# Two shared blocks behind the second and fourth routed unit, lists every six half steps, Sign counts on ScalarE, tables in larger pieces

## The chip, the cores and the metric

One core of a Trainium2 chip (trn2) runs the kernel. The metric is the device time of one execution in microseconds. The engines are TensorE (PE in rows), VectorE (DVE), ScalarE (ACT), GpSimd (POOL) and SyncE (SP), which here only issues transfers. Each engine works through its own queue in order and waits on semaphores.

## What is computed

Two sequences of 2048 rows with 128 channels, 4096 rows in all. `mod` comes from a small product of a condition and gives shifts, scales and gates. The attention is a causal mean. The feed-forward part is a mixture of experts in which a global top-k over all experts and rows picks 8192 pairs, beside a shared expert that every row passes:

```
h = layernorm(x) * (1 + ca) + sa
x = x + ga * causal_mean(h)
xf = (layernorm(x) * (1 + cb) + sb).reshape(4096, 128)
scores = softmax(xf @ gate_weight.T).T                # 8 experts x 4096 rows
vals, idx = top_k(scores.reshape(-1), 8192)
gate = zeros(8, 4096).at[idx // 4096, idx % 4096].add(vals)
y = gelu(xf @ W1[e] + b1[e]) @ W2[e] + b2[e]          # W1 128x512, W2 512x128
out = sum over e of gate[e] * y[e] + gelu(xf @ Ws1 + bs1) @ Ws2 + bs2
x = x + gb * out
```

## The kernel before

**Stages.** Rows stand in 8 blocks of 512 (`NB`). First come both layernorms, the causal mean and the logits of all blocks; the rows go to a table in HBM (`rows_scratch`) on the way. Then a program of steps runs, written out in Python and the same for all engines: step s issues one `up` product (128x512) on TensorE, two steps later (`LAG`) the matching `down` product, with gelu between them on ScalarE. Four steps (`NC`) make a job of 512 rows. The first 8 jobs are the shared expert's blocks (steps 0 to 31), the next 17 are routed units v = 0 to 16 (`NMAIN`), two to an expert. The last four of them (from `LONG1`) stand alone with six steps each.

**Half steps.** Each step has two half steps. In those of the steps 1 to 15 VectorE and TensorE search the top-k threshold bit by bit. Then the lists follow: list v holds the 512 rows that unit v works on. For each, VectorE makes a mask (`idx_mask`, tile HM), TensorE multiplies it (`idx_mm`, eight small matmuls into the bank R and LG; the list's product below), VectorE counts in it (`idx_count`: four passes GJ with an accumulated sum, and small operations up to IDXB). `MASK_AT` places lists 1 to 8 four half steps apart, from step 20 on; lists 9 to 16 come one to a unit, mask at its step 0, product at step 1, count at step 3. Bank R is not given to the next list before this one is read (`v_gread`).

**Routed unit.** GpSimd gathers its 512 rows by four indirect transfers (`gather`, tile XG), TensorE turns them (`xt`), ScalarE copies them (`copy_x`), `up`, gelu, `down`, ScalarE adds the bias (`ye`), TensorE turns back (`yt`, bank R1b), VectorE forms the gate rows GBR and multiplies (`yo`, tile YO, a ring of four, `YR`), and GpSimd scatters by four indirect transfers (`scatter`). For a shared block `finish_shared` (ScalarE), `close` (TensorE, turns into the same bank R1b) and `close` (VectorE, adds to X2) do this.

**Tables.** Two units of one expert never hit a row twice, so units 2e and 2e+1 (e = 0 to 3) scatter without adding into the cleared table e (`sums_scratch`, 2 MB). SyncE loads a table back in pieces of one block (`load_sums`) into four slots (`TBR`): four from step 3 of unit 2e+4 on, once both scatters have landed, the other four each when a slot has been added. VectorE adds them (`add_sums`) in steps 1 and 2 of unit 2e+5. After table 3 SyncE stores X2 to the output (`store_base`), and only then do units 8 to 16 scatter into the output with adding, each pair waiting for the pair before to land.

**GpSimd's queue.** All gathers of lists 0 to 8 (`gathered(-1)` = 36 transfers), scatter 0, two gathers, scatter 1, two gathers and so on to scatter 7, then the 18 gathers that are left, then scatters 8 to 16. The tables are cleared by 16 transfers of 512 KB from ZERO (`clear`), of which 5 stand between the stores of the rows.

## Time and profile before

| | |
|---|---|
| three runs, us | 329.12, 333.8, 334.08 (median 333.8) |
| the profiled execution | 329.44, its span 327.5 |
| busy: PE, DVE, ACT, POOL | 79%, 55%, 43%, 58% of the span |
| mean granted TensorE clock | 0.925 |
| chain that ended last, by engine | PE 45%, POOL 16%, DMA 14%, DVE 9%, issue 8% |
| POOL in the chain, line 1146 (scatter with adding) | 14% |

Times in rows are us from the span's start. A busy share is an average over stages with different limits, so it does not say what a stage waits for; the waits and the chain do. The granted clock is given as a share of TensorE's full 2.4 GHz.

### The profile page before, as it was taken

The page shows a single profiled execution, that of the slowest core. Times are in us where ns is not written, and L with a number is a line of the kernel's source. Part 1 is how long each engine was busy: PE and PEld are TensorE (multiplying, and loading weights), DVE is VectorE, ACT ScalarE, POOL GpSimd, SP SyncE. Part 2 cuts the span into 40 slices and gives each one's busy share as a digit, 9 for nine tenths or more (in the row PEclk, how much of TensorE's full clock was granted, in tenths as well). Part 3 has the DMA queues.
Part 4 walks back from the last instruction along what each step waited for, and adds up shares of the span by engine and source line. Part 5 has one row for each costly group of instructions (what it writes and reads, how often), then busy time and mean ns, then how long its engine had stood idle before and what let it go on. Part 6 is the DMA issues. An engine that isn't in the chain of part 4 may idle for free.

```text
span 327.5 us, 4202 instructions
## 1 busy us (share of the span) xinstructions
PE 259.1 (79%) x1033; PEld 138.2 (42%) x1033; DVE 179.1 (55%) x790; ACT 139.9 (43%) x238; POOL 191.3 (58%) x242
## 2 busy tenths in 40 slices
PE   5889777999999998999999695999998888800000
PEld 1757765343355454545454342444444334600000
DVE  1899865767757776577657769476722321110000
ACT  3668987344353434344444342344544433500000
POOL 5567862000017777777674673577768686858660
PEclk9999997999999999999999999699999999965555
DMA  7912780139998222223165381676984233423320
GB/s 203 335 45 75 189 215 8 32 78 253 72 399 296 60 56 60 56 58 114 43 230 174 104 276 58 209 217 180 362 227 39 25 33 26 39 32 34 31 25 8
DMA packets 31840, 40.72 MB, mean 124 GB/s; under 512 B 7992, under 2 KB 18047, under 8 KB 31808
## 3 DMA queue, kind: packets, MB, share of 16 engines
q1 hardware_dynamic: 23298, 31.10, 32.9%
q0 software_dynamic: 8384, 9.23, 16.0%
q8 instruction: 11, 0.18, 0.3%
q14 instruction: 21, 0.17, 0.2%
q10 hardware_dynamic: 126, 0.04, 0.1%
HBM read 22.62 MB, written 17.73 MB: 123 GB/s over the span
## 4 chain that ended last, share of the span: by engine, by line
PE 45%; POOL 16%; DMA 14%; DVE 9%; issue 8%; ACT 2%; SPq 1%; POOLq 1%; DVEq 0%
POOL out_dram L1146 14%; PE U L1290 9%; PE Y L1332 8%; DMA INV<-sums_scratch 7%; PE Y L1336 7%; PE U L1297 7%; DMA out_dram<-YO,IDXB 4%; PE R1b L1179 3%; PE R L1179 2%; PE Y L1221 2%; PE R L1429 2%; DMA out_dram<-X 2%; DVE X L775 1%; PE LG L1242 1%; DVE ST L598 1%
## 5 line engine op out<-in xcount | busy, mean ns | idle before, releaser
L1121 POOL DMA_INDIRECT R<-rows_scratch,IDXB x68 | 66.8, 983 | 60.1 <-DVE IDXB L923 39.7
L502 ACT ACTIVATE HF<-U,COL 128x512 f32<-128x512 f32 x96 | 65.8, 687 | 78.4 <-PE U L1297 44.8
L1146 POOL DMA_INDIRECT out_dram<-YO,IDXB x36 | 56.3, 1564 | 22.9 <-DMA out_dram<-YO,IDXB 12.4
L1297 PE MATMUL U<-XT,XW 128*128 128x512 f32 x128 | 66.2, 605 | 2.9 <-issue 2.9
L1336 PE MATMUL Y<-HF,XW 128*128 128x512 f32 x128 | 65.9, 607 | 0.0
L1134 POOL DMA_INDIRECT sums_scratch<-YO,IDXB x32 | 32.7, 1023 | 22.7 <-DVE YO L967 14.5
L967 DVE SCALAR_TENSOR_TENSOR YO<-R1b,R,GBR 128x128 f32<-128x128 f32 x64 | 18.0, 344 | 48.4 <-PE R1b L1179 17.9
L1290 PE MATMUL U<-H2F,WS 128*128 128x512 f32 x64 | 35.1, 631 | 0.0
L1297 PEld LDWEIGHTS U<-XT,XW 128*128 128x128 f32 x128 | 22.9, 192 | 27.1 <-issue 23.2
L1332 PE MATMUL Y<-HF,WS 128*128 128x512 f32 x64 | 33.8, 610 | 0.0
L1336 PEld LDWEIGHTS Y<-HF,XW 128*128 128x128 f32 x128 | 23.0, 195 | 19.6 <-issue 19.6
L775 DVE TENSOR_TENSOR X<-INV,X 128x512 f32<-128x512 f32 x32 | 21.2, 689 | 9.6 <-DMA INV<-sums_scratch 8.8
L531 ACT ACTIVATE YE<-Y,COL 128x512 f32<-128x512 f32 x16 | 11.0, 687 | 21.5 <-PE Y L1336 21.5
L947 DVE SCALAR_TENSOR_TENSOR GBR<-DIF,R,GBC 128x128 f32<-128x128 f32 x68 | 19.4, 345 | 0.6
L523 ACT ACTIVATE XT<-R 128x512 f32<-128x512 f32 x17 | 10.1, 597 | 21.2 <-PE R L1179 21.2
L907 DVE TENSOR_SCALAR_CACHE_REDUCE GJ<-R,UC 128x128 f32<-128x128 f32 x51 | 17.8, 348 | 1.2
L741 DVE TENSOR_SCALAR_CACHE_REDUCE TK<-SCT,TI 128x256 f32<-128x256 f32 x30 | 14.4, 479 | 1.1
L1179 PEld LDWEIGHTS R1b<-CST,YE 128*128 128x128 f32 x68 | 7.6, 145 | 17.2 <-ACT YE L531 15.3
L1179 PE MATMUL R1b<-CST,YE 128*128 128x128 f32 x68 | 11.6, 295 | 4.0 <-ACT YE L531 3.1
L1332 PEld LDWEIGHTS Y<-HF,WS 128*128 128x128 f32 x64 | 10.8, 189 | 7.9 <-issue 7.8
L1429 PEld LDWEIGHTS R<-DQ,HM 128*128 128x128 f16 x96 | 6.4, 97 | 14.1 <-DVE HM L882 8.8
L1179 PEld LDWEIGHTS R<-CST,R 128*128 128x128 f32 x72 | 8.8, 141 | 7.9 <-issue 6.6
(216 smaller groups left out, 367.1 us busy)
## 6 DMA issues: line engine op xcount, KB each, us to landing
sums_scratch<-ZERO SPq DMA_DIRECT2D x16, 512.0 KB, 9.1
INV<-sums_scratch SPq DMA_DIRECT2D x32, 256.0 KB, 3.9
XW<-in_wx_dram SPq DMA_DIRECT2D x10, 512.0 KB, 5.1
XW<-in_L_attn_x_dram SPq DMA_DIRECT2D x8, 256.0 KB, 7.2
rows_scratch<-HT SPq DMA_DIRECT2D x8, 256.0 KB, 3.8
out_dram<-X SPq DMA_DIRECT2D x8, 256.0 KB, 4.9
R<-rows_scratch,IDXB POOLq DMA_INDIRECT x68, 2.7
INV<-in_inv_dram SPq DMA_DIRECT2D x3, 256.0 KB, 7.1
```

The costliest lines, as they stand in the source:

```text
L502: eng.activation(HF[:, g % RING, :], UB[g % 2][:, :], ACT.Gelu_apprx_tanh, bias=B1[:, at:at + 1]).then_inc(M["a_gelu"], 1)
L775: eng.tensor_tensor(X2[:, b, :], TB[:, b % TBR, :], X2[:, b, :], ALU.add).then_inc(M["v_add"], 1)
L947: m = eng.scalar_tensor_tensor(GBR[:, t, :], DIF[:, :], XG[:, r, t, D + E:ROW], GBC[:, 0, :], ALU.mult, ALU.add)
L967: m = eng.scalar_tensor_tensor(YO[:, v % YR, t, :], RB[1][:, t * P:(t + 1) * P], gate, GBR[:, t, :], ALU.mult, ALU.mult)
L1121: eng.indirect_dma_start(XG[:, v % XR, s, :], None, rows_dram, bass.IndirectOffsetOnAxis(ap=IDXB[:, v, s:s + 1], axis=0)).then_inc(M[f"ld_ ...
L1134: eng.indirect_dma_start(sums[v // 2], bass.IndirectOffsetOnAxis(ap=IDXB[:, v, s:s + 1], axis=0), YO[:, v % YR, s, :], None).then_inc(M[f" ...
L1146: eng.indirect_dma_start(out, bass.IndirectOffsetOnAxis(ap=IDXB[:, v, s:s + 1], axis=0), YO[:, v % YR, s, :], None, compute_op=ALU.add).th ...
L1179: m = eng.transpose(bank[:, t * P:(t + 1) * P], src(t), IDENT)
L1290: eng.matmul(bank[:, :], WS[:, c * P:(c + 1) * P], H2F[:, u * BLK:(u + 1) * BLK], start=True, stop=True).then_inc(M["pe_up"], 1)
L1297: eng.matmul(bank[:, :], weights(v, 0, c, 0), XT[:, v % 2, :], start=True, stop=True).then_inc(M["pe_up"], 1)
L1332: eng.matmul(bank[:, :], shared_down(g), HF[:, g % RING, :], start=c == 0, stop=c == NC - 1).then_inc(M["pe_dn"], 1)
L1336: eng.matmul(bank[:, :], weights(v, 0, c, 1), HF[:, g % RING, :], start=c == 0, stop=c == NC - 1).then_inc(M["pe_dn"], 1)
```

## The change

- **Order of jobs.** `JOBS` puts shared blocks 0 to 5 first, then routed units 0 and 1, shared block 6, units 2 and 3, shared block 7, units 4 to 16. Unit 0 starts at step 24 instead of 32, unit 4 at step 48 as before. The closes of blocks 4 to 7 move (`CLOSE_AT`); `close` and `yt` share bank R1b in the order in which they come (`free_turned`).
- **Lists.** All lists 1 to 16 are placed six half steps apart, from step 20 on: mask, product one half step later, finish three half steps later. The overflow's operations move into half steps too (`K_OVER`).
- **Counting.** For all lists but list 0, ScalarE takes the four passes (`idx_signs`: Sign of place minus value, summed), and VectorE finishes (`idx_finish`, six small operations).
- **Tables.** Pieces of two blocks (512 KB, 4 KB to a partition) in two slots; X2 is stored in the same pieces. Clearing takes 8 transfers of 1 MB from a zeroed stretch of R1 (`CLEAR`, 8 KB to a partition), memset by GpSimd early on; list 5's gather, which overwrites it, waits for the clears.
- GpSimd's queue keeps its order.

Unit indices in waits become job indices throughout (`UJ`, `SJ`); those lines are left out.

```
-TBR = 4
+TBR = 2
+PAIR = 2 * BLK
+NP = NB // 2
...
 ALONE = NMAIN - 4
-LONG1 = UNIT1 + NC * (ALONE - 1)
-NSTEP = LONG1 + (NC + LAG) * (NMAIN - ALONE + 1)
+JOBS = ([(0, b) for b in range(NB - 2)] + [(1, 0), (1, 1), (0, NB - 2), (1, 2), (1, 3), (0, NB - 1)]
+        + [(1, v) for v in range(4, NU)])
+SJ = [JOBS.index((0, b)) for b in range(NB)]
+UJ = [JOBS.index((1, v)) for v in range(NU)]
+FIRST = NC * UJ[0]
+JLONG = UJ[ALONE - 1]
+JMAIN = UJ[NMAIN - 1] + 1
+LONG1 = NC * JLONG
+NSTEP = LONG1 + (NC + LAG) * (JMAIN - JLONG)
...
 K_MASK, K_TIE, K_CUM, K_DQ, K_IDX = 0, 1, 2, 5, 6
-MASK_AT = {K_IDX - 2 + 4 * v: v for v in range(1, AHEAD)}
-EXTRA = 2
+MASK_AT = {K_IDX + 2 + 6 * (v - 1): v for v in range(1, NMAIN)}
+EXTRA = 10
+K_OVER = K_IDX + 2 + 6 * (EXTRA - 1) + 3
...
-CLOSE_AT = {21: 0, 23: 1, 25: 2, 27: 3, 29: 4, 31: 5, 33: 6, 35: 7}
+CLOSE_AT = {21: 0, 23: 1, 25: 2, 27: 3, 28: 4, 29: 5, NC * SJ[6] + 7: 6, NC * SJ[7] + 7: 7}
...
+def job_step(s):
+
+    if s < LONG1:
+        return s // NC, s % NC
+    return JLONG + (s - LONG1) // (NC + LAG), (s - LONG1) % (NC + LAG)
...
+def left(j):
+
+    return JOBS[j - 1][1] if 0 < j <= JLONG and JOBS[j - 1][0] else -1
...
-        TB = INV
+        TB = INV[:, :, :].rearrange("p (k t) c -> p k (t c)", k=TBR)
...
+        CLEAR = R1[:, 3 * PAIR:5 * PAIR]
...
             def clear(i):
-                e, q = i // NT, i % NT
-                n = NB * NT // NT
-                eng.dma_start(by_partition(sums[e])[:, q * n:(q + 1) * n, :].rearrange("p (a t) c -> p a (t c)", t=NT),
-                              ZERO[:, :].unsqueeze(1).to_broadcast([P, n // NT, BLK])).then_inc(M["st_tz"], 16)
-
-            def load_sums(e, b):
-                if b == 0:
+                e, q = i // 2, i % 2
+                n = NB * NT // 2
+                eng.wait_ge(M["g_clear"], 1)
+                eng.dma_start(by_partition(sums[e])[:, q * n:(q + 1) * n, :],
+                              CLEAR.rearrange("p (t c) -> p t c", c=D)).then_inc(M["st_tz"], 16)
+
+            def load_sums(e, q):
+                if q == 0:
                     for v in (2 * e, 2 * e + 1):
                         eng.wait_ge(M[f"st_sc{v % YR}"], 64 * (v // YR + 1))
-                if NB * e + b >= TBR:
-                    eng.wait_ge(M["v_add"], NB * e + b - TBR + 1)
+                if NP * e + q >= TBR:
+                    eng.wait_ge(M["v_add"], NP * e + q - TBR + 1)
                 else:
                     eng.wait_ge(M["v_ct"], NB)
-                eng.dma_start(TB[:, b % TBR, :].rearrange("p (t c) -> p t c", t=NT),
-                              by_partition(sums[e])[:, b * NT:(b + 1) * NT, :]).then_inc(M[f"ld_tb{b % TBR}"], 16)
-
-            def store_base(b):
-                eng.wait_ge(M["v_add"], NB * (NTAB - 1) + b + 1)
-                eng.dma_start(by_partition(out)[:, b * NT:(b + 1) * NT, :],
-                              X2[:, b, :].rearrange("p (t c) -> p t c", t=NT)).then_inc(M["st_out"], 16)
+                eng.dma_start(TB[:, q % TBR, :].rearrange("p (t c) -> p t c", c=D),
+                              by_partition(sums[e])[:, 2 * q * NT:2 * (q + 1) * NT, :]).then_inc(M[f"ld_tb{q % TBR}"], 16)
+
+            def store_base(q):
+                eng.wait_ge(M["v_add"], NP * (NTAB - 1) + q + 1)
+                eng.dma_start(by_partition(out)[:, 2 * q * NT:2 * (q + 1) * NT, :],
+                              X2[:, 2 * q:2 * q + 2, :].rearrange("p b (t c) -> p (b t) c",
...
-            for i in range(NB - 3, NTAB * NT):
+            for i in range(NB - 3, 2 * NTAB):
...
+            def idx_signs(v):
+
+                eng.wait_ge(M["pe_idx"], v + 1)
+                eng.wait_ge(M["v_idx"], listed(v, 0) - 1)
+                for s in range(NT):
+                    i = NT * (v if v < NS else v - NS) + s
+                    at = RB[2][:, s * (P + 1):s * (P + 1) + P] if s < NT - 1 else LG[:, 0:P]
+                    eng.activation(GJA[:, :], at, ACT.Sign, bias=SIGH[:, i:i + 1], scale=-1.0,
+                                   accum_out=CNB[:, 0, s:s + 1]).then_inc(M["a_cnt"], 1)
+                    eng.wait_ge(M["a_cnt"], NT * (v - 1) + s + 1)
...
-                if c == 2 and 0 < v < ALONE:
-                    ye(v - 1)
+                j, c = job_step(s)
+                if c == 2 and left(j) >= 0:
+                    ye(left(j))
+                if 2 * s - H0 - 2 in MASK_AT:
+                    idx_signs(MASK_AT[2 * s - H0 - 2])
...
-            def add_sums(e, b):
-                eng.wait_ge(M[f"ld_tb{b % TBR}"], 16 * (NB // TBR * e + b // TBR + 1))
+            def add_sums(e, q):
+                eng.wait_ge(M[f"ld_tb{q % TBR}"], 16 * (NP // TBR * e + q // TBR + 1))
                 if e:
-                    eng.wait_ge(M["v_add"], NB * (e - 1) + b + 1)
+                    eng.wait_ge(M["v_add"], NP * (e - 1) + q + 1)
                 else:
-                    eng.wait_ge(M["v_out"], b + 1)
-                eng.tensor_tensor(X2[:, b, :], TB[:, b % TBR, :], X2[:, b, :], ALU.add).then_inc(M["v_add"], 1)
+                    eng.wait_ge(M["v_out"], 2 * q + 2)
+                at = X2[:, 2 * q:2 * q + 2, :].rearrange("p b s -> p (b s)")
+                eng.tensor_tensor(at, TB[:, q % TBR, :], at, ALU.add).then_inc(M["v_add"], 1)
...
-                elif k - 2 in MASK_AT:
-                    idx_count(MASK_AT[k - 2])
+                elif k - 3 in MASK_AT:
+                    idx_finish(MASK_AT[k - 3])
+                if k == K_OVER - 4:
+                    overflow()
+                elif k == K_OVER + 2:
+                    starts()
...
+            def idx_finish(v):
+
+                bank, mid = RB[2], NT - 1
+                c0, c1, c2, c3 = (CNB[:, i, :] for i in range(4))
+                tiles = bank[:, 0:mid * (P + 1)].rearrange("p (s q) -> p s q", s=mid)[:, :, P]
+                eng.wait_ge(M["pe_idx"], v + 1)
+                eng.wait_ge(M["v_idx"], listed(v, 0) - 1)
+                eng.wait_ge(M["a_cnt"], NT * v)
+                n = step("v_ix", eng.tensor_tensor(c2[:, 0:mid], PADM[:, 0:mid], tiles, ALU.subtract))
+                n = step("v_ix", eng.tensor_tensor(c2[:, mid:NT], PADM[:, mid:NT], LG[:, P:P + 1], ALU.subtract))
+                eng.scalar_tensor_tensor(c1[:, 0:mid], c0[:, 0:mid], float(NB * NT // 2), tiles,
+                                         ALU.mult, ALU.add).then_inc(M["v_gread"], 1)
+                eng.scalar_tensor_tensor(c1[:, mid:NT], c0[:, mid:NT], float(NB * NT // 2), LG[:, P:P + 1],
+                                         ALU.mult, ALU.add).then_inc(M["v_gread"], 1)
+                eng.wait_ge(M["v_ix"], n)
+                n = step("v_ix", eng.scalar_tensor_tensor(c3, c0, float(P), c2, ALU.is_ge, ALU.mult))
+                eng.wait_ge(M["v_ix"], n)
+                eng.wait_ge(M["v_gread"], 2 * v + 2)
+                eng.scalar_tensor_tensor(IDXB[:, v, :], c1, float(P * NB * NT // 2), c3, ALU.add,
+                                         ALU.add).then_inc(M["v_idx"], 1)
...
-                    if c == 0:
-                        if v >= 1 and v + AHEAD - 1 < NMAIN:
-                            idx_mask(v + AHEAD - 1)
-                    elif c == 1:
-                        if v == EXTRA:
-                            overflow()
-                        elif v == EXTRA + 1:
-                            starts()
-                        elif v == NS - 2:
-                            biases(NS)
+                    if c == 1 and v == NS - 2:
+                        biases(NS)
                     elif c == NC + LAG - 1:
                         yo(v)
-                    elif c == 3:
-                        if 0 < v < ALONE:
-                            yo(v - 1)
-                        if v >= 1 and v + AHEAD - 1 < NMAIN:
-                            idx_count(v + AHEAD - 1)
+                j, c = job_step(s)
+                if c == 3 and left(j) >= 0:
+                    yo(left(j))
...
+            eng.memset(CLEAR, 0.0).then_inc(M["g_clear"], 1)
...
+                    if v == 3 * PAIR // (NT * ROW):
+                        eng.wait_ge(M["st_tz"], 16 * 2 * NTAB)
...
+                elif k == K_OVER:
+                    overflow()
...
-                if s == UNIT1 - 1:
+                if s == FIRST - 1:
                     xt(0)
                 v, c = unit_step(s)
+                j, c = job_step(s)
+                if c == 2 and left(j) >= 0:
+                    yt(left(j))
+                g = on_step(s - LAG)
+                if g is not None and JOBS[g // NC][0]:
+                    down(g)
                 if v >= 0:
-                    if c == 0 and v == EXTRA + 1:
-                        overflow()
-                    if c == 1 and v >= 1 and v + AHEAD - 1 < NMAIN:
-                        idx_mm(v + AHEAD - 1)
```

TensorE, from list 1's product on (L1429 before, L1490 after; U is an `up`, Y a `down`, L1179 or L1234 four transposes: R1b<-CST,TMP a close, R<-CST,R an `xt`). Before:

```order
L1429 MATMUL LG<-DQ,HM 128x129 x2
L1290 MATMUL U<-H2F,WS 128x512
L1332 MATMUL Y<-HF,WS 128x512
L1179 MATMUL R1b<-CST,TMP 128x128 x4
L1290 MATMUL U<-H2F,WS 128x512
L1332 MATMUL Y<-HF,WS 128x512
L1429 MATMUL R<-DQ,HM 128x129 x6
```

After:

```order
L1490 MATMUL LG<-DQ,HM 128x129 x2
L1346 MATMUL U<-H2F,WS 128x512
L1386 MATMUL Y<-HF,WS 128x512
L1234 MATMUL R1b<-CST,TMP 128x128 x4
L1346 MATMUL U<-H2F,WS 128x512
L1386 MATMUL Y<-HF,WS 128x512
L1346 MATMUL U<-H2F,WS 128x512
L1386 MATMUL Y<-HF,WS 128x512
L1234 MATMUL R1b<-CST,TMP 128x128 x4
L1490 MATMUL R<-DQ,HM 128x129 x6
L1490 MATMUL LG<-DQ,HM 128x129 x2
L1234 MATMUL R<-CST,R 128x128 x4
```

A list's product now has three steps before it instead of two, and the first `xt` follows list 2's product, where before it came after list 6's.

VectorE around the adds of table 0 (L775 before, L813 after; L947 or L1009 with L967 or L1029 is `yo` of unit 4; HM is a mask). Before:

```order
L882 TENSOR_SCALAR HM<-IC,STC 128x512 x2
L775 TENSOR_TENSOR X<-INV,X 128x512 x8
L947 SCALAR_TENSOR_TENSOR GBR<-DIF,R,GBC 128x128 x4
L967 SCALAR_TENSOR_TENSOR YO<-R1b,R,GBR 128x128 x4
L897 TENSOR_TENSOR CNB<-PADM,R 128x3
```

After:

```order
L924 TENSOR_SCALAR HM<-IC,STC 128x512 x2
L813 TENSOR_TENSOR X<-INV,X 128x1024 x2
L974 TENSOR_TENSOR CNB<-PADM,R 128x3
L975 TENSOR_TENSOR CNB<-PADM,LG 128x1
L976 SCALAR_TENSOR_TENSOR CNB<-CNB,R 128x3
L978 SCALAR_TENSOR_TENSOR CNB<-CNB,LG 128x1
L981 SCALAR_TENSOR_TENSOR CNB<-CNB 128x4
L984 SCALAR_TENSOR_TENSOR IDXB<-CNB 128x4
L813 TENSOR_TENSOR X<-INV,X 128x1024 x2
L1009 SCALAR_TENSOR_TENSOR GBR<-DIF,R,GBC 128x128 x4
L1029 SCALAR_TENSOR_TENSOR YO<-R1b,R,GBR 128x128 x4
L924 TENSOR_SCALAR HM<-IC,STC 128x512 x2
```

Before, mask 13 stands ahead of the adds and mask 14 behind them, YO 4 and the count of list 13. Now mask 12 stands ahead, list 12 is finished between the two halves, and mask 13 comes right behind YO 4.

## Rows read from the trace of the kernel before

**Rows 1.** Chain that ended last: start us, us, what (three of its last pieces).

```profile
226.69 2.45 DVE X L775 x4
...
229.16 4.28 DMA INV<-sums_scratch
...
234.79 5.76 DMA out_dram<-X
```

**Rows 2.** Timeline of POOL: start, us, engine, line, operation [idle before it <-releaser].

```profile
97.28 1.23 POOL L1121 DMA_INDIRECT R<-rows_scratch,IDXB  x1 [39.69 <-DVE IDXB L923]
...
142.88 1.00 POOL L1134 DMA_INDIRECT sums_scratch<-YO,IDXB  x1 [0.30 <-issue]
...
148.25 0.99 POOL L1121 DMA_INDIRECT R<-rows_scratch,IDXB  x1 [0.30 <-issue]
...
150.81 1.00 POOL L1134 DMA_INDIRECT sums_scratch<-YO,IDXB  x1 [0.31 <-issue]
...
201.22 1.00 POOL L1134 DMA_INDIRECT sums_scratch<-YO,IDXB  x1 [4.98 <-DVE YO L967]
...
241.39 1.62 POOL L1146 DMA_INDIRECT out_dram<-YO,IDXB  x1 [1.43 <-DMA out_dram<-X]
```

**Rows 3.** Timeline of PE, from list 1's product on (99.52 the matmul behind it).

```profile
99.52 1.07 PE L1290 MATMUL U<-H2F,WS 128*128 128x512 f32 x2
...
119.33 1.02 PE L1290 MATMUL U<-H2F,WS 128*128 128x512 f32 x2
...
121.05 0.51 PE L1429 MATMUL R<-DQ,HM 128*128 128x129 f16 x6
...
123.28 0.60 PE L1179 MATMUL R1b<-CST,TMP 128*128 128x128 f32 x4
...
125.05 1.10 PE L1297 MATMUL U<-XT,XW 128*128 128x512 f32 x2 [0.73 <-issue]
...
183.52 0.52 PE L1429 MATMUL R<-DQ,HM 128*128 128x129 f16 x6 [2.69 <-DVE HM L882]
...
203.91 0.83 PE L1429 MATMUL R<-DQO,HM 128*128 128x129 f16 x6 [3.41 <-DVE HM L882]
```

**Rows 4.** Timeline of DVE: adds of table 0, YO 4, mask 14.

```profile
170.90 2.71 DVE L775 TENSOR_TENSOR X<-INV,X 128x512 f32<-128x512 f32 x4
...
177.24 1.34 DVE L775 TENSOR_TENSOR X<-INV,X 128x512 f32<-128x512 f32 x2 [0.80 <-DMA INV<-sums_scratch]
...
179.67 1.13 DVE L967 SCALAR_TENSOR_TENSOR YO<-R1b,R,GBR 128x128 f32<-128x128 f32 x4
...
182.84 0.62 DVE L882 TENSOR_SCALAR HM<-IC,STC 128x512 f16<-128x512 f16 x2
```

**Rows 5.** DMA issues by line: KB each, median us to landing.

```profile
XW<-in_wx_dram SPq DMA_DIRECT2D x10, 512.0 KB, 5.1
...
sums_scratch<-YO,IDXB POOLq DMA_INDIRECT x32, 2.3
```

**Rows 6.** The same view for 146 to 152 us: the expert load alone.

```profile
XW<-in_wx_dram SPq DMA_DIRECT2D x1, 512.0 KB, 3.4
```

**Rows 7.** Groups of instructions by line: busy us, mean ns of one.

```profile
L565 ACT ACTIVATE DQ<-R,UC 128x128 f16<-128x128 f32 x2 | 0.6, 366 | 1.3 <-PE R L1394 1.3
...
L907 DVE TENSOR_SCALAR_CACHE_REDUCE GJ<-R,UC 128x128 f32<-128x128 f32 x51 | 17.8, 348 | 1.2
```

**Rows 8.** Stretches: us, busy by engine (x), then granted clock, DMA share, GB/s.

```profile
183.50:187.00 3.50, 3.48 (x18) 1.94 (x19) 1.41 (x6) 1.38 (x2) 2.73 (x3) 1.00 0.32 83
...
204.00:208.00 4.00, 4.00 (x12) 2.04 (x13) 0.92 (x4) 0.69 (x1) 3.09 (x4) 0.50 0.24 61
208.00:212.00 4.00, 4.00 (x14) 2.34 (x13) 2.48 (x13) 1.39 (x3) 1.60 (x2) 0.76 0.93 295
```

**Rows 9.** Timeline of POOL at the start: a memset, and the first work that waits.

```profile
1.06 0.52 POOL L1026 MEMSET ZERO<- 128x512 f32 x1
...
5.88 0.20 POOL L1046 TENSOR_SCALAR VE<-MV 128x4 f32<-128x4 f32 x1 [2.11 <-DVE MV L601]
```

More of the change, by code:

```diff
@@ L1329, in down @@
                     free_bank(u)
-                if u < NB:
+                if not routed:
                     eng.wait_ge(M["ld_ws"], 16)
@@ L1472, in tensor @@
                 g = on_step(s - LAG)
[L1473 removed]
+                if g is not None and not JOBS[g // NC][0]:
                     down(g)
```

145 lines of the change are left out of this document (69 added, 76 removed).

## The prediction

> **What bounds the kernel now.** I read the chain of waits from its end first. The last piece is GpSimd's queue: scatter-adds into the output from 241.39 us to the end, 36 of them, which nothing but their own queue and the landing of a pair delays. This tail is 329.44 - 241.4 = 88 us and the change leaves it alone. So the question is only when the first of them (unit 8's) may start. Two chains meet there within 1.4 us. One is the order of GpSimd's queue: gathers of lists 0 to 8, then scatter 0, two gathers, scatter 1 and so on, then 18 gathers, then the scatter-adds [rows 2]. The other goes through TensorE, VectorE and the fourth table: its adds start at 226.69, the last reload takes 4.28, the base is stored in 5.76 [rows 1].
>
> TensorE's timeline shows it packed from 99 to 203 except in front of two list products, at 183.52 after 2.69 idle and at 203.91 after 3.41 [rows 3]. VectorE's timeline says why: it stands in the adds of a table (170.90 to 178.6), whose second half waits for transfers that may start only when a piece is added, then forms YO, then the mask that TensorE wants [rows 4]. GpSimd waits for the same YO (4.98 at 201.22) [rows 2].
>
> **Early part.** The new memset has 2048 columns where the one of 512 took 0.52, so about 2.1 us; GpSimd was idle 2.11 us before its first real work at 5.88 [rows 9]. It fits; I count 0, at most 0.3. The clears carry the same 8 MB in longer rows, and nothing waits for them before list 5's gather or scatter 0, far later. I count 0. The built ScalarE program loads function tables four times in both kernels, so Sign adds no table load. The first routed unit starts eight steps earlier and needs list 0 gathered. GpSimd starts those four gathers at 97.28, the last at about 101.2; if they land like a scatter (2.3 [rows 2, 5]) that is 103.5. TensorE turns them after three more steps, two closes and a list behind 99.52, at 105.9. Margin 2.4 us, no wait; if the cover goes, each us late is a us for TensorE there.
>
> **The lists come later.** A list is now due every third step, not every second. From the end of list 1's product (99.52 [rows 3]) to list 8's the new order of TensorE has 41 matmuls of 512 columns, 13 groups of four transposes and 6 other lists. An up and a down take 1.72 together (119.33 to 121.05), so 0.86 each; a list with two such takes 2.23, so 0.51; four transposes 0.44; the start of the first routed unit waits 0.7 (123.28 to 125.05: 1.77 for two groups) [rows 3]. Sum: 35.3 + 5.7 + 3.1 + 0.7 = 44.8; list 8's product ends at 145. Four Sign passes have no row. Nearest is ScalarE's 128x128 from PSUM with a bias column, 0.37; with accumulation I take 0.42 each, bounds 0.37 and twice that. VectorE's rest is the 2.04 between YO's end and the next mask less four counts of 0.35 [rows 4, 7], say 0.9 with its waits. List 8 is ready at 147.8 (149.3 with the dear Sign). ScalarE has room: per unit 2.8 us of gelu, 1.3 of copies and 2.2 of Sign in 8.4.
>
> GpSimd then gathers list 8 (a gather every 1.28 [rows 2]): 152.9. Scatter 0 (5.37) 158.3, two gathers 160.8, scatter 1 166.2. Before, scatter 0 began at 142.88. So the units run one and two jobs earlier, but their sums reach the tables about **10 us later**; that is the point of the change that works against it. YO is long ready; the queue order decides. Scatter 1's last issue is at 164.9, landing 2.3 [rows 5]: table 0 can be read from 167.2. Scatters 2 and 3 then run without a wait, and scatter 4 is reached at 184. In SyncE's queue the expert load ahead of table 0 waits for unit 3, which now ends a job earlier, so it is out of the way and the table waits for scatter 1 alone.
>
> **The pieces.** 512 KB with 4 KB rows. Lower row: the one expert load that ran nearly alone has this size and row length and took 3.4 [rows 6]. Upper row: the median of the ten such loads, 5.1, four of which were issued together [rows 5]. Only two pieces are out at once, so I take 3.5, and 3.9 for one issued 1.35 behind another. Here the Trainium skill stands against the change. "DMA: Bandwidth & Descriptors", Bandwidth, Measured, gives 0.95 us busy for 64 KB and 6.15 us for 1 MB, and its anatomy of one DMA adds some 2 us until the write is confirmed; my estimate from it for 512 KB is 5.4. By it the slow rival below would be the forecast; the row of 3.4 speaks against it.
>
> An add of 1024 columns is 2 x 0.68 = 1.35 (2.71 for four of 512 [rows 4]). Table 0: first pieces land at 170.8, adds end at 172.2 and 173.5; reloads land at 175.7 and 177.4; adds end at 178.8, against 178.6 before. The later start is paid by the transfer that before was late anyway. YO takes 2.2 and the mask 0.7 [rows 4]: TensorE gets list 13's mask at 181.9. By the counting above (30 matmuls, 7 groups, 5 lists, about 1 for the overflow transposes) it is there at 177 and waits **4.9 us**, one step earlier in its program than the 2.69 before.
>
> The clock: after 3.41 idle it stood at 0.50 for 204 to 208 and 0.76 to 212, a loss of 2.0 + 1.0 = 3.0 us; after 2.69 it stayed at 1.00 [rows 8]. So I charge 3.0 for the 4.9. [...]
>
> Table 1: list 14's product ends at 182.4 + 6.1 + 0.5 + 3.0 = 192.0; Sign and the rest bring 194.8; adds to 197.5, mask 15 at 198.3 (TensorE waits 1.2); reloads land at 199.7 and 201.4, adds end at 202.8; list 15's rest, YO, mask 16: 206.6. TensorE is there at 205.1, waits 1.7, and keeps its clock. List 16's product starts at 206.8 against 203.91, but the 3.0 lost behind it before is not lost now. Table 3's adds start at 226.7 + 2.9 - 3.0 = 226.6, end at 234.5 with the pieces above (before 229.16 + 4.28 + 0.7 = 234.1); from there to the first scatter-add 7.2 before [rows 1, 2], 0.5 more for a last piece of twice the size: 242.2. GpSimd's own chain: YO 6 at 205.9, scatter 6, two gathers, scatter 7, 18 gathers: 5.4 + 2.6 + 5.4 + 23.0 gives 242.3. Both are 0.9 behind 241.39. Sum: 329.44 + 0.9 = **330.3**.
>
> **Rivals.**
> - *The pieces take 5.1 and 5.5.* For it: the median [rows 5], and gathers and scatters share the engines. Against: 3.4 [rows 6]. Table 0's adds end at 182.0, TensorE waits 8 and loses its clock; list 16's product comes at 211.4, after a wait of 3 that costs the clock again; table 3's adds run 234.1 to 243.6; first scatter-add at 251.3. **339.4**, slower. Nearly 6 us per us of piece; it decides from about 4.5.
> - *The clock stays up behind table 0.* For it: 2.69 did no harm; against: 3.41 did. All after it is 3 earlier, list 16 still waits under 2: both chains end near 239.2. **327.3**.
> - *VectorE, freed of 1.2 us per list, never keeps GpSimd waiting.* Then its queue alone counts: 152.9 + 8 x 5.4 + 32 x 1.28 = 237. **325**. Against: scatter 6 needs YO 6, behind table 1. It is the floor; nothing that happens behind list 8 brings more.
>
> **Numbers.** Of the three runs shown (329.12, 333.8, 334.08; median 333.8) the profiled execution, 329.44, stands with the lowest, 4.4 below the median. The 330.3 is made against the profiled one; some runs may carry the other 4 us, so I say **331**. About 2% is what a measurement here can tell from no change, that is 327 to 340.5 around the median. Chances: forecast 0.50, pieces slow 0.18, clock up 0.20, floor 0.12. Slow pieces count as slower (0.17 with a rest that stays inside); the floor and a third of the clock case as faster (0.18); the rest is within 2% (0.65). Range 324 to 340: from the floor to the slow pieces.
>
> **What the profile would show.** Gathers no longer packed: GpSimd idle 1 to 3 us before each list up to 8, scatter 0 at 153. The first table load issued at 167, landing within 3.4 to 4 us. TensorE's one long wait before list 13's product, near 177 to 182, with the clock halved behind it; none over 2 us before list 16's. The first scatter-add into the output at 242. I am wrong if scatter 0 starts before 150, if the pieces take over 4.5, or if a wait appears before the first routed units because list 0's or 1's rows have not landed (the margin there is 2.4 us).

## The result, and the profile after

| | before | after |
|---|---|---|
| median of 10 runs each, us | 331.8 (329.1 to 334.6) | 340.1 (335.3 to 342.0) |
| ratio of the times | | 1.022, 95% interval 1.015 to 1.029 |
| profiled execution, its span | 329.44, 327.5 | 338.09, 336.3 |
| busy share of the span: PE, DVE, ACT, POOL | 79%, 55%, 43%, 58% | 78%, 46%, 49%, 58% |
| product of list 0, us from the span's start | 95.04 | 97.58 |
| first scatter-add into the output | 241.39 | 250.24 |

The change makes the kernel about 2% slower. A ratio compares only the executions within 1.5% of the fastest of their kernel, so it can differ a little from that of the medians (1.025 here). The tail behind the first scatter-add is as long as before, as forecast, so the 8.8 us that the span of the profiled execution grew lie ahead of it: 2.5 ahead of the product of list 0, 6.3 behind.

GpSimd's timeline after (start, duration, what; in brackets the idle time before and who ended it), against [rows 2]:

```profile
99.82 1.23 POOL L1176 DMA_INDIRECT R<-rows_scratch,IDXB  x1 [41.99 <-DVE IDXB L964]
...
121.17 0.94 POOL L1176 DMA_INDIRECT R<-rows_scratch,IDXB  x1 [3.80 <-DVE IDXB L984]
...
153.95 0.94 POOL L1176 DMA_INDIRECT R<-rows_scratch,IDXB  x1 [1.52 <-DVE IDXB L984]
...
158.94 1.00 POOL L1189 DMA_INDIRECT sums_scratch<-YO,IDXB  x1 [0.30 <-issue]
...
211.80 1.11 POOL L1189 DMA_INDIRECT sums_scratch<-YO,IDXB  x1 [5.16 <-DVE YO L1029]
...
250.24 1.62 POOL L1201 DMA_INDIRECT out_dram<-YO,IDXB  x1 [0.30 <-issue]
```

The first gather of a list now stands behind its IDXB, list after list. Scatter 0 starts at 158.94; before it was 142.88.

TensorE's timeline after, against [rows 3]:

```profile
97.58 0.51 PE L1490 MATMUL R<-DQ,HM 128*128 128x129 f16 x6
...
130.51 0.52 PE L1490 MATMUL R<-DQ,HM 128*128 128x129 f16 x6 [0.88 <-DVE HM L924]
...
148.84 0.51 PE L1490 MATMUL R<-DQ,HM 128*128 128x129 f16 x6
...
188.87 0.83 PE L1490 MATMUL R<-DQ,HM 128*128 128x129 f16 x6 [4.23 <-DVE HM L924]
...
212.10 0.52 PE L1490 MATMUL R<-DQO,HM 128*128 128x129 f16 x6 [1.81 <-DVE HM L924]
```

The rows are the products of lists 0, 5, 8, 13 and 16. The two long waits are the forecast ones (4.9 before list 13, 1.7 before list 16).

The tables' way: first the DMA pieces of the chain that ended last (start, us), then VectorE's additions of table 0 and the last of table 3:

```profile
170.70 2.24 DMA sums_scratch<-YO,IDXB
...
173.38 5.29 DMA INV<-sums_scratch
...
179.95 4.87 DMA INV<-sums_scratch
...
203.00 4.48 DMA INV<-sums_scratch
...
234.67 5.72 DMA INV<-sums_scratch
...
241.66 4.58 DMA out_dram<-X
```

```profile
177.22 1.23 DVE L813 TENSOR_TENSOR X<-INV,X 128x1024 f32<-128x1024 f32 x1
178.69 1.22 DVE L813 TENSOR_TENSOR X<-INV,X 128x1024 f32<-128x1024 f32 x1 [0.25 <-DMA INV<-sums_scratch]
...
184.84 1.23 DVE L813 TENSOR_TENSOR X<-INV,X 128x1024 f32<-128x1024 f32 x1 [1.05 <-DMA INV<-sums_scratch]
187.15 1.13 DVE L1029 SCALAR_TENSOR_TENSOR YO<-R1b,R,GBR 128x128 f32<-128x128 f32 x4
...
240.41 1.23 DVE L813 TENSOR_TENSOR X<-INV,X 128x1024 f32<-128x1024 f32 x1 [1.85 <-DMA INV<-sums_scratch]
```

A piece of 512 KB takes 5.3, 4.9, 4.5 and 5.7 us where the chain runs through it; in the chain before, a piece of 256 KB took 4.28 [rows 1]. Table 0's last addition ends at 186.07, 7.5 later than before, and list 13's mask waits behind it. The base is stored at 246.24, 4.0 before the first scatter-add, so here GpSimd's queue alone sets when that starts.

ScalarE's timeline after, around list 8:

```profile
149.04 0.69 ACT L524 ACTIVATE HF<-U,COL 128x512 f32<-128x512 f32 x1 [1.02 <-PE U L1352]
150.41 0.69 ACT L564 ACTIVATE YE<-Y,COL 128x512 f32<-128x512 f32 x1 [0.69 <-PE Y L1390]
151.00 0.36 ACT L548 ACTIVATE GJA<-R,UC 128x128 f32<-128x128 f32 x1
151.25 0.20 ACT L548 ACTIVATION_READ_ACCUMULATOR GJA<-R,UC 128x1 f32 x1
151.48 0.37 ACT L548 ACTIVATE GJA<-R,UC 128x128 f32<-128x128 f32 x1
```

The product of list 8 is done at 149.5, but the Sign passes start at 151.00, behind a gelu and a YE in ScalarE's own queue. Each brings a second instruction, the read of the accumulator, so the passes stand 0.48 us apart.

### The profile page after: what moved, and what is told of

Read it like the earlier page. It is cut to its first block, busy times and chain, and to the rows that moved or that the text cites. A ratio compares the mean times of both kernels' runs of the same rounds, so it can differ in the third digit from the quotient of the medians.

```text
span 336.3 us, 4159 instructions
## 1 busy us (share of the span) xinstructions
PE 261.0 (78%) x1033; PEld 138.6 (41%) x1033; DVE 154.9 (46%) x646; ACT 166.3 (49%) x366; POOL 194.5 (58%) x243
## 4 chain that ended last, share of the span: by engine, by line
POOL 29%; PE 28%; issue 15%; DMA 13%; DVE 8%; ACT 3%; POOLq 1%; SPq 0%; DVEq 0%
POOL out_dram L1201 14%; POOL R L1176 11%; DMA INV<-sums_scratch 6%; PE U L1346 6%; PE Y L1386 5%; DMA out_dram<-YO,IDXB 4%; PE Y L1390 3%; PE U L1352 3%; POOL sums_scratch L1189 2%; DVE X L813 2%; PE Y L1276 2%; PE R L1234 2%; PE R1b L1234 1%; DMA out_dram<-X 1%; PE LG L1297 1%
## 5 line engine op out<-in xcount | busy, mean ns | idle before, releaser
L1176 POOL DMA_INDIRECT R<-rows_scratch,IDXB x68 | 67.5, 992 | 76.3 <-DVE IDXB L964 42.0
L524 ACT ACTIVATE HF<-U,COL 128x512 f32<-128x512 f32 x96 | 65.4, 687 | 58.3 <-PE U L1352 29.2
L1189 POOL DMA_INDIRECT sums_scratch<-YO,IDXB x32 | 33.8, 1056 | 14.6 <-issue 9.1
L1346 PE MATMUL U<-H2F,WS 128*128 128x512 f32 x64 | 36.3, 650 | 0.0
L1386 PE MATMUL Y<-HF,WS 128*128 128x512 f32 x64 | 34.8, 626 | 0.0
L1029 DVE SCALAR_TENSOR_TENSOR YO<-R1b,R,GBR 128x128 f32<-128x128 f32 x64 | 18.0, 345 | 30.0 <-DMA out_dram<-YO,IDXB 26.7
L813 DVE TENSOR_TENSOR X<-INV,X 128x1024 f32<-128x1024 f32 x16 | 19.4, 1225 | 12.3 <-DMA INV<-sums_scratch 12.3
L548 ACT ACTIVATE GJA<-R,UC 128x128 f32<-128x128 f32 x48 | 17.6, 366 | 10.3 <-PE LG L1490 9.2
L1009 DVE SCALAR_TENSOR_TENSOR GBR<-DIF,R,GBC 128x128 f32<-128x128 f32 x68 | 19.5, 346 | 0.7
L974 DVE TENSOR_TENSOR CNB<-PADM,R 128x3 f32<-128x3 f32 x16 | 2.5, 157 | 35.1 <-ACT GJA L548 35.1
L804 DVE TENSOR_TENSOR X<-R1b,X 128x512 f32<-128x512 f32 x8 | 5.5, 691 | 20.6 <-PE R1b L1234 20.6
L1490 PE MATMUL R<-DQ,HM 128*128 128x129 f16 x96 | 8.5, 226 | 8.2 <-DVE HM L924 7.7
L1234 PE MATMUL R1b<-CST,YE 128*128 128x128 f32 x68 | 11.0, 284 | 4.0 <-ACT YE L564 3.1
```

The source lines that it names most:

```text
L524: eng.activation(HF[:, g % RING, :], UB[g % 2][:, :], ACT.Gelu_apprx_tanh, bias=B1[:, at:at + 1]).then_inc(M["a_gelu"], 1)
L813: eng.tensor_tensor(at, TB[:, q % TBR, :], at, ALU.add).then_inc(M["v_add"], 1)
L1009: m = eng.scalar_tensor_tensor(GBR[:, t, :], DIF[:, :], XG[:, r, t, D + E:ROW], GBC[:, 0, :], ALU.mult, ALU.add)
L1029: m = eng.scalar_tensor_tensor(YO[:, v % YR, t, :], RB[1][:, t * P:(t + 1) * P], gate, GBR[:, t, :], ALU.mult, ALU.mult)
L1176: eng.indirect_dma_start(XG[:, v % XR, s, :], None, rows_dram, bass.IndirectOffsetOnAxis(ap=IDXB[:, v, s:s + 1], axis=0)).then_inc(M[f"ld_ ...
L1189: eng.indirect_dma_start(sums[v // 2], bass.IndirectOffsetOnAxis(ap=IDXB[:, v, s:s + 1], axis=0), YO[:, v % YR, s, :], None).then_inc(M[f" ...
```

## The experiments

All were run in five rounds beside the kernel before. The column "own stretch" is the time from the product of list 0 to the first scatter-add in the profile of each: it leaves out the early part, which differs between executions (last group). It is of one execution each: for the kernel before again one of 334.5 us (median 332.9), for "after, counts as before" one of 341.5 (median 338.3).

| kernel | ratio, 95% interval | own stretch, us |
|---|---|---|
| before; again | 1; 0.999 (0.995 to 1.004) | 146.4; 149.6 |
| after; again | 1.022 (1.015 to 1.029); 1.029 (1.023 to 1.034) | 152.7; 155.7 |
| after, pieces as before | 1.017 (1.011 to 1.022) | 151.4 |
| after, counts as before | 1.011 (1.004 to 1.018) | 154.1 |
| after, clears as before | 1.022 (1.015 to 1.029) | 157.4 |
| order of jobs and lists alone; again | 1.009 (1.005 to 1.014); 1.010 (1.005 to 1.015) | 149.3; 147.1 |
| order and Sign passes | 1.016 (1.008 to 1.023) | 150.4 |
| pieces alone | 1.014 (1.008 to 1.020) | 150.6 |

**The changed kernel again, fewer lists ahead, lists closer, small pieces.** The first four were measured side by side: the changed kernel itself; scatter 0 behind six lists' gathers; lists four half steps apart; tables and base in 256 KB and four slots. The comments in these cuts of code are labels.

```
-    return max(NT * AHEAD + PER_GAP * (v + 1), NT * (v + 4))      # six ahead
+    return max(NT * 6 + PER_GAP * (v + 1), NT * (v + 4))
...
-MASK_AT = {K_IDX + 2 + 6 * (v - 1): v for v in range(1, NMAIN)}   # lists at four
+MASK_AT = {K_IDX + 2 + 4 * (v - 1): v for v in range(1, NMAIN)}
...
-TBR = 2                                                           # small pieces
+TBR = 4
```

> The changed kernel once more, as it stands, beside the runs that follow. Its profiled run lost 2.5 us before the first list (product of list 0 at 97.58 against 95.04), while TensorE's clock stood at 0.50 from 54 to 62 us. If that loss is the change's (longer clears at 30 to 50 us), the profile shows the clock low until 62 again and list 0's product near 97.6. If it is the state of the clock in one execution, it falls as in the kernel before, list 0's product comes near 95 and the time near 336. Ratio to the kernel before near 1.022 either way.

> The changed kernel with GpSimd's queue altered alone: scatter 0 stands behind the gathers of lists 0 to 5 (24) instead of 0 to 8 (36). Theory A, the queue: the lists' slower pace holds scatter 0 behind list 8's gather (158.9), so the tables are late and this is the cost. Then scatter 0 starts near 139, table 0 is loaded 15 us earlier and the first scatter-add into the output moves from 250.2 by 5 us or more, to 335 or below. Theory B, TensorE and VectorE are late by themselves: VectorE reached table 0's adds at 177.2, only 1.5 us before its second piece had landed at 178.7, and the store behind table 3 ended at about 249. Then only 1 to 2 us come back (338).

> The changed kernel with the lists four half steps apart instead of six, nothing else. Lists 9 to 16 then all stand ahead of table 0's adds. Theory A (lists late, they hold the queue) expects scatter 0 near 147 instead of 158.9. Theory B (TensorE waits for masks behind the adds) expects the waits of 4.2 and 1.8 us before list products to vanish, and the clock to stay up. Both expect 5 to 8 us, near 333. If the pieces of 512 KB are the cause instead (theory C), VectorE's stand in the adds remains 9 us a table and less than 3 us come back (337 or more).

> The changed kernel with the tables and the base in pieces of one block (256 KB) in four slots again, as before the change. Theory C (the pieces are the cost): table 3's adds ran 9.35 us against 7.5, table 0's and 1's 1 to 2 us longer too, so 4 us or more come back, 335 to 336. Theories A and B: only the last table's 1.9 us and about 1 us of YO 6, so 2 us (338), and scatter 0 stays at 158.

Measured: 341.1; 354.1 (1.069, 1.064 to 1.075); 356.3 (1.078, 1.073 to 1.083); 336.5. The changed kernel again had the product of list 0 at 98.87, later still, with the clock at 0.50 until past 62. With six ahead table 0 is in time, as wanted: TensorE waits 3.26 before list 13 and its clock stays up. But units late in the program then lack their rows. TensorE's timeline of that kernel:

```profile
207.40 0.66 PE L1234 MATMUL R<-CST,R 128*128 128x128 f32 x4 [2.68 <-DMA R<-rows_scratch,IDXB]
...
228.70 1.11 PE L1234 MATMUL R<-CST,R 128*128 128x128 f32 x4 [10.75 <-DMA R<-rows_scratch,IDXB]
```

and GpSimd's says where the gathers were:

```profile
187.74 1.11 POOL L1189 DMA_INDIRECT sums_scratch<-YO,IDXB  x1 [13.97 <-DVE YO L1029]
...
213.81 1.11 POOL L1189 DMA_INDIRECT sums_scratch<-YO,IDXB  x1 [9.48 <-DVE YO L1029]
```

The scatters come up before their YO exists, GpSimd stands 14 and 9.5 us in front of them, and the gathers behind them stand too. With lists four half steps apart the same happens from another side: TensorE waits for masks, because `idx_finish` stands one half step ahead of the next mask in VectorE's queue and waits there for ScalarE (29.7 us in eight waits between 100 and 185 us, the longest 5.5). TensorE's timeline of that kernel:

```profile
137.55 0.52 PE L1490 MATMUL R<-DQ,HM 128*128 128x129 f16 x6 [3.53 <-DVE HM L924]
...
157.44 0.83 PE L1490 MATMUL R<-DQ,HM 128*128 128x129 f16 x6 [3.86 <-DVE HM L924]
```

Neither shows that an earlier scatter 0 would have saved the change. The small pieces give back 1.2%: their interval does not touch that of the changed kernel measured beside them (1.023 to 1.034), though it overlaps that of its first measurement. Done alone, below, they settle it.

**Clears, counts, and the order alone.** Four more, side by side: the changed kernel with its clears as before; with its counts on VectorE as before; with pieces, clears and counts all as before, which leaves the order of jobs and the lists six apart; and that with lists four apart (the overflow's place `K_OVER` moves with the lists).

```
-                elif k - 3 in MASK_AT:              # counts as before
-                    idx_finish(MASK_AT[k - 3])
+                elif k - 2 in MASK_AT:
+                    idx_count(MASK_AT[k - 2])
...
-            eng.memset(CLEAR, 0.0).then_inc(M["g_clear"], 1)   # clears as before
```

> The changed kernel with its clears as before: sixteen of 512 KB that read one block of zeros again and again, no memset of 8 KB of row buffers, no wait at list 5. Four profiles with the new clears had the product of list 0 at 96.7 to 98.9 us where before had 95.0, with the clock at 0.50 for 4 to 10 us from 52 us instead of 2 to 3. Theory 1, the new clears do this (the DMA engines moved 301 to 372 GB/s at 40 to 50 us where before had 179 to 251): product of list 0 back at 95.0 to 95.5, time 337.5 to 338.5 against 341.1. Theory 2, the moved blocks or the state of the execution do it: product of list 0 stays at 96.7 to 98.9, time 340.5 to 341.5.

> The changed kernel with the lists' places counted on VectorE (is_le with accumulation, as before), no Sign passes on ScalarE. Theory 1, the Sign passes cost because each list's finish on VectorE stands 1.3 to 2.8 us behind them and the next mask behind that: TensorE's waits for masks between 90 and 185 us fall from about 5 to under 2, list 8 ready at 152 instead of 154, time 338 to 339.5. Theory 2, they are cheap, and the four 0.35 us counts on VectorE take as much from the additions and from YO: 340.5 to 342. Theory 3, they pay for themselves (VectorE had 179 us of work before and 155 after): 343 or more.

> The changed kernel with pieces of 256 KB, clears and counts all as before: what is left is the order of the blocks, the lists six half steps apart and the tenth list's overflow. If the order and pace cost nothing and the three undone parts carry the loss (pieces 4.6 measured, clears 3, counts 2): 331 to 333, ratio near 1.00. If the order or the pace of the lists costs by itself (scatter 0 behind eight lists six half steps apart): 335 to 338, with table 0's loads at 169 or later and a wait of over 3 us before the product of list 13.

> The same with the lists four half steps apart, counts on VectorE. If the lists' pace was what the scatters waited for, and the Sign passes were what made a pace of four fail (356.3 with them: each mask stood 1 half step behind a finish that waited up to 5.3 us for ScalarE): scatter 0 at about 135 to 142, no wait before list 13, clock up, 326 to 329. If VectorE or TensorE can't do a list every four half steps even so: masks waited for by over 1 us each, YO late, 335 or more.

Measured: 341.2, 338.3, 334.7, and 339.6 (1.018, 1.011 to 1.024). No cost of the clears shows (1.022, against 1.022 and 1.029 with the new ones), and the product of list 0 stays late without them (97.87), so theory 1 of that run is out. VectorE's counts look better than ScalarE's Sign passes in this kernel, but 1.011 and the 1.022 of its neighbour have intervals that overlap. The order alone costs about 1% by the times. Lists at four are worse with VectorE's counts too: masks are waited for (3.69 at 147.86) and GpSimd waits 23.6 us in four waits for YO, so the Sign passes were not the only reason that a pace of four failed.

**The kernel before again, and large pieces alone in it; other paces.** Of the last two, one places the lists five half steps apart, the other lists 1 to 8 four and the later ones six, both with the order alone.

```
-TBR = 4                                             # large pieces in the kernel before
+TBR = 2
...
-MASK_AT = {K_IDX + 2 + 6 * (v - 1): v for v in range(1, NMAIN)}
+MASK_AT = {K_IDX + 2 + 5 * (v - 1): v for v in range(1, NMAIN)}
...
+MASK_AT = {K_IDX + 2 + 4 * (v - 1) + 2 * max(v - AHEAD + 1, 0): v for v in range(1, NMAIN)}
```

> The kernel before, unchanged, in an execution profiled anew. Question: is the product of list 0 at 95.0, with the clock back at 1.00 by 58 us, its property or that of one execution? Of seven profiles of kernels of the changed kind five had the clock at 0.50 until 62 us or later, with list 0 at 97.6 to 98.9, and two had it back by 60. If it is the execution: list 0 may come at 95 to 98 and the spans spread with it; if the changed kernels all lose it by what they have in common: 95.0 to 95.5 again. Time 331 to 333, ratio 1.00.

> The kernel before with one thing of the change: tables and base in pieces of 512 KB in two slots. Undoing this in the changed kernel gave 1.2% (336.5 against 341.1). Theory, pieces cost by themselves (each addition waits for a later end of its piece, and with two slots the next load starts only then): table 3's additions 9 to 9.8 us instead of 8.6 (225.56 to 234.15), time 334 to 335.5. Rival, they cost only where scatter 0 is late: 331 to 332.5.

> Order of the blocks alone (pieces, clears, counts as before), with lists five half steps apart. Six gave 334.7 with GpSimd idle for 12.5 us in six waits for lists and scatter 0 at 156; four gave 339.6, no wait for lists, scatter 0 at 144.5, but TensorE waiting 6.4 us for masks at 130 to 168 us. If the two losses trade smoothly, five is about the best: scatter 0 at 149 to 151, masks waited for under 3 us, 331.5 to 334. If TensorE's mask waits set in as soon as a list has fewer than six half steps: 335 to 338.

> The same with lists 1 to 8 four half steps apart, as the kernel before has them, and the later ones six. If it is the early eight lists' pace that the scatters hang on, and the waits for masks come from later lists at four: scatter 0 at 143 to 146, table 0's loads in time, 329 to 332. If the waits come where shared and routed blocks are mixed, whatever the pace after: TensorE waits over 4 us for masks before 150 us, 335 or more.

Measured: 332.9; 335.7; 336.3 (1.012, 1.007 to 1.017); 336.9 (1.015, 1.009 to 1.022). Large pieces cost 1.4% by themselves, in a kernel whose scatter 0 is at 142.86. Table 3's additions in that kernel, from VectorE's timeline:

```profile
230.29 2.35 DVE L778 TENSOR_TENSOR X<-INV,X 128x1024 f32<-128x1024 f32 x2
236.00 1.23 DVE L778 TENSOR_TENSOR X<-INV,X 128x1024 f32<-128x1024 f32 x1 [3.35 <-DMA INV<-sums_scratch]
239.04 1.23 DVE L778 TENSOR_TENSOR X<-INV,X 128x1024 f32<-128x1024 f32 x1 [1.82 <-DMA INV<-sums_scratch]
```

They take 10.0 us, to 240.27. In the kernel before they ran from 226.61 to 234.14, 7.5 us, and 8.7 when it was profiled again. The third piece may start only when the first addition is done, and two slots keep two transfers under way where four slots keep four. It costs at table 0 as well: the wait before list 13 is 4.66 where two profiles of the kernel before have 2.69 and 3.15, and only here did the clock fall behind it (0.50 from 185 to 189 us, where both others stayed at 1.00):

```profile
185.45 0.83 PE L1432 MATMUL R<-DQ,HM 128*128 128x129 f16 x6 [4.66 <-DVE HM L885]
```

Size of piece, number of slots and the base's larger stores were changed together; which of them costs isn't separated.

None of the three other paces makes the order profitable; with lists five apart or mixed, scatter 0 comes at 147 in both, and GpSimd waits for YO instead (14.5 and 21.0 us in all).

**How far the gathers should be ahead.** Six more, on why the order alone costs, and what the Sign passes cost beside it.

```
-    return max(NT * AHEAD + PER_GAP * (v + 1), NT * (v + 4))
+    return max(NT * 8 + PER_GAP * (v + 1), NT * (v + 4))     # also 7 and 10
```

> The order of the blocks alone (lists six half steps apart; pieces, clears and counts as before), a second time, beside the next three on one chip. If 1.0092 was the order's own price: 1.006 to 1.012 again. Its profile then was one with the clock at 0.50 until 62 us; in a profile with the clock back by 60, list 0 at 95 to 96.7 and a span about 2.5 us shorter.

> The same with the changed kernel's Sign passes (clears and pieces as before): the Sign passes alone, beside the run before this. If the Sign passes cost 0.7 to 1.4%, as undoing them did in the changed kernel with large pieces (1.0286 to 1.011): 337 to 339.5. If what they cost depended on the large pieces: within 1 us of the run before this.

> The order of the blocks alone, with scatter 0 one list earlier in GpSimd's queue (behind the gathers of eight lists, not nine). GpSimd was idle for 12.5 us in six waits for lists before scatter 0 at 156; if that idle time is the order's price: scatter 0 at 151, first scatter-add 2 us earlier, 331 to 333, and no wait of TensorE for gathered rows, whose gathers then stand one list less ahead. If the gathers need their lead, as with six lists ahead: rows waited for at 200 to 230 us, 336 or more.

> The same with seven lists ahead of scatter 0. If lead is what counts below eight: worse than eight, 336 or more, with rows waited for by 1 to 5 us; if GpSimd's idle time counts: scatter 0 at 144 to 146, 330 to 333.

> The kernel before with scatter 0 one list later in GpSimd's queue, behind the gathers of ten lists. With the blocks reordered each list less of lead cost more: nine 1.010, eight 1.018, seven 1.030 (and six, with the whole change, 1.069). If lead goes on being worth more than early tables: 329 to 331, ratio under 1. If nine is the turning point (scatter 0 then at 148 instead of 142.9, table 0's loads later, the wait before list 13 longer than 3.4): 333 to 336.

> The order of the blocks alone with ten lists ahead of scatter 0. Here list 9 is ready later still (about 157), so scatter 0 starts at about 162 instead of 155. If lead goes on counting: 331 to 333. If nine is the turning point: table 0's loads after 175, the wait before list 13 over 5 us with the clock down behind it, 338 to 341.

| lists ahead of scatter 0 | scatter 0 at, us (behind list 0's product) | GpSimd idle for lists 1 on, for YO, before the first scatter-add | ratio |
|---|---|---|---|
| order alone, 7 | 144.8 (47.0) | 11.0, 14.6, 0 | 1.030 (1.026 to 1.034) |
| order alone, 8 | 151.2 (52.0) | 10.8, 8.6, 0 | 1.018 (1.013 to 1.023) |
| order alone, 9 | 154.8 (58.4) | 12.5, 4.1, 0.7 | 1.010 (1.005 to 1.015) |
| order alone, 10 | 164.5 (65.4) | 14.5, 4.7, 4.7 | 1.029 (1.017 to 1.040) |
| before, 9 | 142.9 (47.8) | 0, 14.5, 1.4 | 1 |
| before, 10 | 152.0 (54.2) | 1.5, 5.8, 6.0 | 1.000 (0.994 to 1.006) |

The idle columns are sums over the waits view, from 90 us to the first scatter-add. In the kernel before, scatter 0 started 9.2 us later, 6.4 of it behind the product of list 0, without any cost in the times: what GpSimd waits for lists and YO falls from 14.5 to 7.3, and the store of the base takes over (6.0, first scatter-add at 242.25). So a scatter 0 that is 6 us late is not a loss by itself. In the reordered kernel the 12.5 us of waiting for lists are new; it waits little for YO instead, and all three together, 17.3, are 1.4 above before. Each list less of lead only turns this into more waiting for YO (19.4 and 25.6 in all); with ten it is 23.9. Own stretch less this idle time is 130 to 131 us in all six, so the idle time is what the stretches differ by. With seven and eight ahead the first scatter-add ends GpSimd's own queue, with no wait before it (0.3), and with seven TensorE once lacks its rows too (6.94 at 226.61); with ten it is the tables' chain, as TensorE's and GpSimd's timelines of that kernel show:

```profile
192.29 0.83 PE L1451 MATMUL R<-DQ,HM 128*128 128x129 f16 x6 [7.75 <-DVE HM L908]
```

```profile
253.16 1.62 POOL L1162 DMA_INDIRECT out_dram<-YO,IDXB  x1 [4.66 <-DMA out_dram<-X]
```

The Sign passes beside the order: 337.3 against 332.8, ratios 1.016 and 1.010, whose intervals overlap. By this pair alone their cost is not shown; undoing them in the changed kernel (1.011, whose interval lies below the 1.023 to 1.034 of the changed kernel run again, but not wholly below the 1.015 to 1.029 of its first measurement) points to 1.1 to 1.8%. The waits say where it goes: with lists six half steps apart GpSimd waits 12.5 us for lists 1 on in the three profiles with VectorE's counts and nine lists ahead, and 16.5 or 16.6 in the five with Sign passes.

**The early part.** Half speed of TensorE lasted from about 53 to 56 us in the profile of before and from 52 to 63 in that of after. The views by window of after, and of the kernel before with ten lists ahead:

```profile
58.00:60.00 2.00, 2.00 (x4) 0.78 (x5) 0.73 (x5) 0.15 (x1) 0.00 (x0) 0.50 0.00 0
60.00:62.00 2.00, 2.00 (x4) 0.78 (x4) 0.77 (x6) 0.54 (x1) 0.00 (x0) 0.50 0.00 0
```

```profile
58.00:60.00 2.00, 2.00 (x4) 0.70 (x3) 0.73 (x5) 0.63 (x1) 0.00 (x0) 0.50 0.00 0
60.00:62.00 2.00, 2.00 (x4) 0.70 (x3) 0.80 (x7) 0.06 (x1) 0.00 (x0) 0.50 0.00 0
```

That kernel differs from before by nothing ahead of 140 us, and its list 0 comes at 97.79. The long dip can thus come without the change, though it was in 11 of 16 profiles of the changed kind and in 1 of 4 of the kind before. The dip isn't the whole of the early time either: list 0's product came at 94.7 to 97.7 in the eight profiles with the short dip and at 97.6 to 99.4 in the twelve with the long one. Whether the change makes the long dip more frequent stays open; 2.5 us in half more of the executions would be 0.4%. The stretches don't size the order's 1% (3.3 us) well: 149.3 and 147.1 are 2.9 and 0.7 longer than the 146.4 of before, and no longer than the 149.6 of its execution of 334.5.

## Why the prediction was wrong

Forecast was 331, no change that a measurement could tell; measured were 340.1 and 2.2% more, just outside the range. The step that failed is the time at which list 8 is ready and table 0 is added: the Sign passes were priced as if ScalarE stood free at the product's end, and the pieces at 3.5 and 3.9 us where the chain took 4.5 to 5.7. The 18 gathers behind scatter 7 were the third term too small.

**By its steps.** Beyond the 2.5 us ahead of list 0, the stretch to the first scatter-add took 152.7; forecast were 242.3 - 95.04 = 147.3. The 5.4 between them, with 2.5 taken off each time of after:

- *List 8's product at 145*: came at 146.9 (end). TensorE waited 0.45 and 0.88 for masks of lists on the way, which the count of matmuls had without waits; the rest is spread. **1.9 us.**
- *List 8 ready 2.8 behind it*: took 4.5. Four Sign passes took 1.92 against 1.7, so their price was near, though each brought an accumulator read that I had not known; the step that failed was starting them at the product's end. They stand in ScalarE's in-order queue behind a gelu and a YE, which itself waited 0.69 for TensorE, and began 1.5 us later. **1.7 us.**
- *Scatter 0 at 152.9*: 156.4; *table 0 readable at 167.2*: 170.5. Nothing added here; the count of GpSimd's queue held.
- *Pieces of 3.5 and 3.9*: 4.5 to 5.7 on the chain, median of all 4.0. The prediction's own sign, pieces over 4.5, came on the chain and not at the median. Table 0's load to last addition took 12.7 against 11.6, table 3's additions 9.4 against 7.9. **1.1 us** at table 0; the 1.5 at table 3 were off the path, since the base was stored 4.0 us early. The times give the pieces more, 1.2% when undone and 1.4% when done alone (about 4 us), the largest part that stands clear of noise. In the kernel before a fall of the clock explains some of it (4.66, above); in the changed one the clock fell with small pieces too (4.35 before list 13), and the rest isn't located. The row of 3.4 [rows 6] was of a transfer that ran nearly alone, and the tables' do not. For the Trainium skill's estimate ("DMA: Bandwidth & Descriptors", Measured: 5.4 worked out for 512 KB) the chain's 5.29, 4.87 and 5.72 speak; the median, 4.0, does not. Its figures are for transfers that GpSimd issues, and SyncE issues these. I had weighed it and taken the lower row.
- *Waits 4.9 with a fall of the clock, then 1.7 without*: 4.23 and 1.81. Right, but the fall cost 1.7 us, not 3.0, which gave some of the above back (granted clock in the third column from the end):

```profile
188.80:192.00 3.20, 3.13 (x11) 1.97 (x12) 0.01 (x1) 1.83 (x8) 2.59 (x3) 0.51 0.23 55
192.00:196.00 4.00, 4.00 (x13) 1.68 (x12) 3.13 (x15) 2.06 (x3) 2.97 (x4) 0.97 0.34 96
...
212.00:216.00 4.00, 3.90 (x21) 2.15 (x22) 0.04 (x1) 2.22 (x9) 3.09 (x4) 1.00 0.37 96
```

- *Scatter 6 at 205.9, first scatter-add 36.4 behind*: 209.3, then 38.4, mostly since the 18 gathers that are left took 24.8, not 23.0. **2 us.** Forecast was that GpSimd's queue and the tables' chain end together, at 242.3 and 242.2; the tables' chain came 4.0 us ahead (246.24 against 250.24).
- *Early part 0*: no run speaks against it for memset and clears (clears as before: 1.022). The 2.5 us ahead of list 0 in the profile are open (last group).

**The base.** The sum was made against a profiled execution of 329.44. The kernel before profiled again, in an execution of 334.5, had a span of 332.6 and waited 5.34 before list 16, with the same code, where [rows 3] have 3.41:

```profile
208.05 0.83 PE L1429 MATMUL R<-DQO,HM 128*128 128x129 f16 x6 [5.34 <-DVE HM L882]
```

I had lifted 330.3 to 331 for such runs; the median of ten, 331.8, is 2.4 above the profiled 329.44, so 332.7 would have been the number. That is 1.7 of the 9.1 us between 331 and 340.1.

**The rivals.** Slow pieces (339.4) gave nearly the measured time, and slow pieces are a part shown, but the nearness is luck: 5.1 and 5.5 were not reached at the median, and its chain (8 us of wait before list 13, table 3's additions from 234.1) is not the measured one (4.23, from 232.29). The rest was no rival of mine: Sign passes queued behind ScalarE's other work. I had also seen that scatter 0 comes 10 us late and called it the point against the change. Behind list 0's product it comes 13.5 us later. The first 6.4 of that were free in the kernel before; what the rest costs by itself no run shows. With ten lists ahead of it in the new order, 17.5 later, the first scatter-add waits for the tables' chain.

No version tried is faster than the kernel before. Ten lists ahead in it equals it; the order of jobs alone is 1% above.

## What to carry over

When a list or a mask is made by several engines in order, price the place in each engine's queue and not only the instructions: here 1.5 us of queue outweighed 0.2 of instruction. Where a ring of slots feeds a reader, fewer and larger pieces can cost even at the same bytes, as here 1.4%: each wait is for the end of a larger transfer, and fewer are under way. In a queue that mixes prefetches and results, add up the idle time in front of both kinds and in front of what the queue ends in: moving one ahead of the other turns waiting of one kind into waiting of another, so look at the sum. Sums of 15.9 and 13.3 gave the same time here, and from 17.3 to 25.6 it rose with them.
